# Unread products of the identity in two openings, and the last output pairs in front of the last row sums

**Profiler page.** One profiled execution on the slowest core, in us unless ns is written; L12 is line 12 of the kernel. 1 busy time (PEld: TensorE's weight loads), 2 busy tenths in 40 slices (PEclk: granted clock), 3 DMA queues, 4 the chain that ended last, 5 costly groups with the idle time before them and its releaser, 6 DMA issues.

```text
span 1141.2 us, 17895 instructions
## 1 busy us (share of the span) xinstructions
PE 1083.3 (95%) x5456; PEld 716.6 (63%) x5456; DVE 833.5 (73%) x1249; ACT 557.7 (49%) x816; POOL 744.9 (65%) x405
## 2 busy tenths in 40 slices
PE   3889998799999999999999999999999999999997
PEld 3889996545656565656565656565656666566554
DVE  7999985678777776777677776777677777767642
ACT  4746543345454545444544454445444545454553
POOL 3466635367766776677667766676667666867765
PEclk8999998699999999999999999999999999999998
DMA  5533236654445544554455436543654274516400
GB/s 198 187 109 115 89 111 148 139 139 98 98 105 147 116 89 103 147 116 97 98 133 124 107 82 149 121 102 75 156 120 111 56 175 104 126 44 145 101 2 19
DMA packets 86427, 128.37 MB, mean 112 GB/s; under 512 B 27498, under 2 KB 45420, under 8 KB 85872
## 3 DMA queue, kind: packets, MB, share of 16 engines
q1 hardware_dynamic: 86240, 126.81, 45.7%
q10 hardware_dynamic: 144, 1.05, 0.3%
HBM read 22.43 MB, written 16.78 MB: 34 GB/s over the span
## 4 chain that ended last, share of the span: by engine, by line
PE 76%; DVE 4%; issue 2%; DMA 1%; POOL 1%; ACT 0%; SPq 0%; DVEq 0%; POOLq 0%
PE a_bank_o L1346 20%; PE a_bank_s L1332 12%; PE a_bank_m L1307 10%; PE a_bank_s L1333 10%; PE a_bank_f L1270 8%; PE a_bank_f L89 7%; PE a_bank_d L1357 5%; PE a_bank_f L1258 2%; DVE kept_work L1117 1%; DVE a_mx L1140 1%; DVE kept_work L1132 1%; DMA a_q<-kept_qs 1%; POOL a_psum L956 0%; PE a_bank_m L1280 0%; PE a_bank_s L1280 0%
## 5 line engine op out<-in xcount | busy, mean ns | idle before, releaser
L1140 DVE TENSOR_REDUCE a_mx<-a_bank_m 128x2 f32<-128x1024 f32 x251 | 306.3, 1220 | 222.2 <-PE a_bank_m L1307 222.2
L1062 ACT ACTIVATE a_p<-a_bank_s 128x1024 f32<-128x1024 f32 x256 | 262.5, 1025 | 352.0 <-PE a_bank_s L1333 351.3
L956 POOL TENSOR_TENSOR a_psum<-a_psum,a_p 128x1024 f32<-128x1024 f32 x128 | 308.5, 2410 | 28.4 <-ACT a_p L1062 22.7
L952 POOL TENSOR_TENSOR a_psum<-a_p 128x1024 f32<-128x1024 f32 x64 | 157.2, 2456 | 243.3 <-PE a_bank_d L1357 129.9
L1346 PE MATMUL a_bank_o<-a_p,a_v 128*64 128x512 f32 x1024 | 250.7, 605 | 0.1
L1332 PE MATMUL a_bank_s<-a_q,a_k 68*128 68x512 f32 x512 | 219.2, 428 | 2.6 <-DVE a_mx L1140 1.4
L1333 PE MATMUL a_bank_s<-a_q,a_k 128*128 128x512 f32 x512 | 204.2, 399 | 0.0
L1332 PEld LDWEIGHTS a_bank_s<-a_q,a_k 68*128 68x128 f32 x512 | 97.4, 190 | 134.5 <-issue 85.4
L1307 PE MATMUL a_bank_m<-a_k,a_q 66*128 66x512 f32 x502 | 166.4, 413 | 16.0 <-DVE a_mx L1140 14.7
L1346 PEld LDWEIGHTS a_bank_o<-a_p,a_v 128*64 128x64 f32 x1024 | 63.4, 136 | 120.0 <-issue 116.9
L1307 PEld LDWEIGHTS a_bank_m<-a_k,a_q 66*128 66x128 f32 x502 | 91.0, 193 | 48.3 <-DVE a_mx L1140 25.9
(11 more groups left out here) (194 smaller groups left out, 1658.9 us busy)
## 6 DMA issues: line engine op xcount, KB each, us to landing
a_q<-kept_qs SPq DMA_DIRECT2D x128, 256.0 KB, 4.4
kept_work<-kept_qs SPq DMA_DIRECT2D x128, 128.0 KB, 2.3
a_q<-kept_qs SPq DMA_DIRECT2D x128, 128.0 KB, 2.3
a_k<-kept_work SPq DMA_DIRECT2D x96, 128.0 KB, 4.0
kept_xT<-scratch_xt SPq DMA_DIRECT2D x8, 1024.0 KB, 5.1
kept_qs<-in_x SPq DMA_DIRECT2D x8, 512.0 KB, 4.1
scratch_xt<-xTh SPq DMA_DIRECT2D x8, 512.0 KB, 4.5
scratch_xt<-xTl SPq DMA_DIRECT2D x8, 512.0 KB, 5.2
```

What stands on the lines that cost most here:

```text
L952: pool.tensor_tensor(psum[:], p[:, 0], p[:, 1], ALU.add).then_inc(psum_done, 1)
L956: pool.tensor_tensor(psum[:], psum[:], p[:, kt], ALU.add).then_inc(psum_done, 1)
L1062: act.activation(p[:, kt], bank_s[:], ACT.Exp).then_inc(exp_done, 1)
L1140: dve.tensor_reduce(mx[:, parity, 2 * i:2 * i + 2], bank[:], axis=AX.X, op=ALU.max).then_inc(max_done, 1)
```

**Old kernel.**

| what | value |
|---|---|
| median of three runs (range) | 1142.69 us (1142.44 to 1144.25) |
| the profiled execution: its own time, its span | 1142.94 us, 1141.2 us |
| mean granted TensorE clock over the span | 0.978 |
| TensorE, VectorE, GpSimd, ScalarE busy | 95%, 73%, 65%, 49% of the span |
| TensorE's clock at 10-20 us | 0.81, TensorE busy 3.27 of 10 us |
| TensorE's clock at 205-210 and 210-215 us | 0.50 and 0.50, busy 3.33 and 4.33 of 5 us |
| TensorE's clock at 215-220 and 220-225 us | 0.73 and 0.66, busy 4.23 and 4.12 of 5 us |
| TensorE's clock at 230-240 us | 1.00, busy 10.00 of 10 us |
| TensorE's clock at 1120-1130 us | 0.78, busy 6.22 of 10 us |

**Reference program.**

```python
xn = _layernorm(x)
# attention: 16 query heads, 4 key heads, head width 64, rotary embedding, ALiBi bias
attn = softmax(q @ k.T / 8 + slopes * (j - i))
a = (attn @ v).reshape(b, l, H * HD) @ Wo
# feed-forward: the half of each batch's tokens with the highest scores
top_scores, top_idx = top_k(xn @ w_router, L // 2)
f = scatter(sigmoid(top_scores) * (gelu(xn[top_idx] @ W1 + b1) @ W2 + b2))
return x + a + f
```

**Modification.** A helper `occupy` multiplies the 128x128 identity by itself into a bank that nobody reads before it is overwritten. It is called in three places on TensorE: 24 times after the first batch's transposed scores in the first half; 2 times (6 after the last) behind those of the first head's maxima that have no projection behind them; and 1, 3 and 6 times behind the first three maxima of the second head. The wait `after_values` moves ahead of the first of these. At the end, `last_output` takes the range of pairs to do: pairs 0 to 2 now stand in front of the last `row_sums`, and pair 3 stays behind it.

```diff
--- before.py
+++ after.py
@@ -89,6 +89,12 @@
             last = pe.matmul(bank[:], w[:, k, columns], xT[:, part, k], start=(i == 0), stop=(i == 3 * DK - 1))
             i += 1
     last.then_inc(done, 1)
+
+
+def occupy(pe, bank, ident, times):
+
+    for _ in range(times):
+        pe.matmul(bank[:, 0:P], ident[:], ident[:], start=True, stop=True)
 
 
 def swap_halves(sp, dst, src, done):
@@ -579,6 +585,8 @@
                     last = pe.transpose(bank_row[:, t * P:(t + 1) * P],
                                         score[:, par, t:t + 1].to_broadcast([P, P]), ident[:])
                 last.then_inc(srow_mm, 1)
+                if isinstance(f, int) and f == 0:
+                    occupy(pe, bank_y[0], ident, 24)
             if b is not None:
                 if isinstance(b, int) and b == 0:
                     pe.wait_ge(w_lo, 1)
@@ -1272,7 +1280,7 @@
                     i += 1
             last.then_inc(wo_mm, 1)
 
-        def last_output():
+        def last_output(pairs):
 
             def project_pair(pair, parts, start, stop):
                 for t in range(TT):
@@ -1282,13 +1290,17 @@
                     if stop:
                         last.then_inc(wo_mm, 1)
 
-            for pair in range(OT - 1):
-                pe.wait_ge(ol_done, PAIRS * B - OT + pair + 1)
-                project_pair(pair, ((oh, Woh), (ol, Woh), (oh, Wol)), pair == 0, False)
-            pe.wait_ge(oh_done, PAIRS * B)
-            project_pair(OT - 1, ((oh, Woh), (oh, Wol)), False, False)
-            pe.wait_ge(ol_done, PAIRS * B)
-            project_pair(OT - 1, ((ol, Woh),), False, True)
+            for pair in pairs:
+                if pair == 0:
+                    pe.wait_ge(exp_done, UNITS * STEPS)
+                if pair < OT - 1:
+                    pe.wait_ge(ol_done, PAIRS * B - OT + pair + 1)
+                    project_pair(pair, ((oh, Woh), (ol, Woh), (oh, Wol)), pair == 0, False)
+                else:
+                    pe.wait_ge(oh_done, PAIRS * B)
+                    project_pair(pair, ((oh, Woh), (oh, Wol)), False, False)
+                    pe.wait_ge(ol_done, PAIRS * B)
+                    project_pair(pair, ((ol, Woh),), False, True)
 
         def maxima(b, g, i, bank=bank_m, behind=0):
 
@@ -1369,10 +1381,13 @@
             if i in (TT, TT + 1):
                 after_query(1, i - TT)
                 queries(2, i - TT)
-        after_values(0, 1)
+            elif i > 1:
+                after_values(0, 1)
+                occupy(pe, bank_o, ident, 6 if i == UNITS - 1 else 2)
         transpose_maxima(0, 0)
         for i in range(UNITS - AHEAD):
             maxima(0, 1, i, FIRST[i % 2], 1)
+            occupy(pe, bank_o, ident, (1, 3, 6)[i])
 
         def body(b):
 
@@ -1462,8 +1477,9 @@
 
         batches(pe, body)
         weighted_values(B - 1, KV - 1, UNITS - 1)
+        last_output(range(OT - 1))
         row_sums(2 * STEPS - 1, None)
-        last_output()
+        last_output(range(OT - 1, OT))
 
 
 def build_program(nc, dram):
```

**Effect.** Slower: a run takes 0.57% more time than it did.

The changed kernel took 1150.22 us (median of 12 runs, 1146.08 to 1152.27) where the kernel before took 1142.97 us (12 runs, 1142.17 to 1147.55). The ratio is 1.0057, with a 95% interval of 1.0044 to 1.0070: slower by more than 0.2%, and outside the range that was given.

A forecast was written before the change was run, and what follows sets the result against it. It took the loop as TensorE-bound, but the first half's opening as held by VectorE and most of the second's by reductions and query rows. Sum: 1142.7 - 0.3 - 2.3 + 0.9 = 1141.0 us, range 1138.0 to 1144.0 us.

The forecast's parts named there:

- a faster TensorE there waits for VectorE: First half's opening, 20 to 30 us: VectorE is busy 9.96 of 10 us, so a higher TensorE clock gains only 0.3 us.
- The unread products buy clock and nothing else: Both openings: unread products only raise TensorE's clock, so they pay only where TensorE is the bound at 1.2 GHz.
- I count 2.3 us gained: Second half's opening: of about 8 us at the low clock, most alternates with VectorE or query rows; 2.3 us gained.
- which the TensorE-bound loop keeps: Loop after the second half's opening: bound by TensorE, it keeps the 2.3 us gained in the opening.
- At the end the move costs. I count 0.9 us lost.: End: pair 2 waits for its low part, so the row sums begin 2.6 us later or more; 0.9 us lost.
- the saving of up to 0.9 us from a higher clock: Last row sums: at the high clock they save up to 0.9 us of 1.98 us.
- the 1.2 us of slack: End, before the change: last low part ready at 1134.80 us, its products began at 1135.99 us; 1.2 us was slack.
- The way to a slower time that was named: Openings and end: clock falls despite fillers, pair 2 and row sums run low; 1145.5 us; chance of slower by over 0.2%: 0.12.

**Why the prediction was wrong.**

The forecast was 1141.0 us, gains of 0.3 us in the first half and 2.3 us in the second half's opening, less 0.9 us at the end; the kernel took 1150.22 us against 1142.97 us. Outright: the change lost in three places, in the profiled execution 3.0 us in the second half's opening, 3.1 us in the loop and 2.5 us at the end, of a span that grew by 8.6 us. By the times, the largest loss that one edit makes by itself is that of the 24 unread products (fillers) in the first half. They move TensorE's fetch of instructions onto the transfer of the first query rows that the second half's opening waits for: with these products alone the kernel was slower by 0.34% (0.13% to 0.54%), and with the fetch moved out of the way and the products kept by 0.03% (-0.19% to 0.25%).

**The first half: "a faster TensorE there waits for VectorE".** As far as the clock goes, this held. The clock at 20 to 30 us rose from 0.67 to 0.84, VectorE stayed at 9.96 of 10 us, and the half ended within 0.1 us of where it had. In three of the four traces with these products it ended within 0.4 us of that; in the one with the old end put back it ended 1.4 us later, for a reason that is not shown.

**"The unread products buy clock and nothing else": this step failed.** 24 products are also 96 instructions in front of all that follows. TensorE's instructions arrive by DMA in packets of 0.02 MB, and with 96 more in front, the packet that had come at 196 us came at 184 us. There, one of the query transfers took 10.2 us in place of 7.2 us, and the first maxima began 3.1 us later. With 96 instructions that only wait, and no product, one query transfer took 9.8 us; with the products and 60 more instructions, so that the packet came at 176 to 178 us, none took over 7.3 us. Of all eight traces, the four with a fetch at 182 to 188 us have a query transfer of 9.8 to 10.5 us, and the four with the fetch elsewhere have none over 7.3 us. In the same four, one of the four instructions that issue these transfers on SyncE took 1.8 to 2.2 us, where none took over 0.7 us in the others. Why one small packet costs a transfer on another queue 3 us is not shown.

The Trainium skill, in Runtime: NRT & Kernel Launch, section Instruction fetch mechanics, says that each engine fetches its program in 16 KiB blocks of 256 instructions by a DMA queue of its own, and that crossing a block costs "one DMA tail-bump, mostly hidden". The packets of 0.02 MB agree with it, and so does a packet that moves with the count of TensorE's instructions; "mostly hidden" does not hold for this one fetch, where the cost fell on another queue's transfer and was 3.0 us.

**"I count 2.3 us gained" in the second opening.** By themselves the unread products of the second half bring about that: the kernel with only them took 1141.39 us against 1143.87 us, a ratio of 0.9979 (0.9967 to 0.9991). That the time fits is partly luck. In the profiled execution the opening gained 1.4 us, or 2.0 us counted from its first maxima, which began 0.6 us later; the loop gave 1.7 us back, and 0.8 us came at the end, where nothing had been changed.

In the whole change the gain came too, and was lost again. At 218 us the changed kernel was level with the kernel before (217.91 against 218.03 us), although its first maxima had begun 3.1 us later. Then a second slow transfer, of query rows whose halves are swapped, took 4.34 us in place of 2.35 us, again beside a fetch of instructions; TensorE waited 4.01 us, and by 232 us the kernel was 2.97 us behind. Against the kernel with these products alone it was behind by 1.95 us at 218 us, 3.58 us right after that wait and 4.35 us at 232 us. In the two traces with a fetch at 216 to 220 us this transfer took 4.34 and 3.66 us, in the six others 2.33 to 2.36 us. It takes both sets of unread products to bring a fetch there: with the first half's alone it came at 236 us, with the second half's alone at 232 us. So the gain and the loss of the two sets do not simply add up. No run moved this fetch by itself.

**"... which the TensorE-bound loop keeps": this step failed too, in the profiled execution.** The loop keeps a delay, but it does not always keep its pace. Once per batch TensorE pauses about 1.6 us there. In the trace before, the clock fell behind none of the seven pauses; after, it fell behind two, for 1.6 us each, though the pauses themselves were equal. With the old end put back it fell behind one of seven, with the second half's products alone behind one, and with the first half's alone behind none, though the loop then also ran 3.6 us late. The fall behind the first pause stands in all three traces that have the second half's unread products and in none of the five without them, so these products may bring it about; one trace of each kernel does not settle that, and what decides is not shown. Nor is it shown how much of the 3.1 us belongs to the change, for the kernel before has slower executions too: of 31, six took 1147.2 to 1148.5 us at a mean clock of 0.974 to 0.979, and the others at most 1144.8 us at 0.978 to 0.984.

The Trainium skill, in TensorE: Matmul & The Clock Gate, Part 1, says that the gate follows how busy the array has been and that its watch runs freely and does not restart with a kernel. The unequal consequences of equal pauses in the traces fit that, but no run here tests it.

**"At the end the move costs. I count 0.9 us lost."** The mechanism was right: three of the four last pairs of the output projection now stand in front of the last row sums, and the third, pair 2, waits for its low part. Its size was off. The row sums began 3.05 us later than before, counted from the last weighted values, where 2.6 us or more was forecast; the saving of up to 0.9 us from a higher clock did not come, for TensorE stood idle for 1.91 us in front of pair 2 and the row sums took 1.97 us, as before; and of the 1.2 us of slack 0.6 us was left unused, because the products of the last pair's high part then ran at the low clock: its low part was ready at 1143.92 us and waited for them until 1144.49 us. The end cost 2.5 us in the changed kernel, 3.0 us with the new end alone, and nothing with the old end and all the unread products (16.30 us from the last weighted values to the last store, before 16.40 us).

**The way to a slower time that was named** had the clock fall in both openings in spite of the fillers and stay low through pair 2 and the row sums, and priced it at 1145.5 us. Only parts of it came. In the first opening the clock rose. In the second it was low at 190 to 200 us (0.53), but there TensorE was idle for 5.63 us because the query rows came late, which was not among the reasons, and at 205 to 220 us it was 1.00. The row sums did run low.

**What to carry to other kernels.**

Instructions that compute nothing still take room in the program: after adding some, compare in the DMA view where the fetches of instructions fell, and keep them away from a transfer that work is waiting for. Before moving work in front of a long chain, list every wait in the moved work, not only the first: two of the three output pairs moved here filled the pause, and the third waited 1.9 us and held the chain up. Where a pause of 1.6 us in a loop is sometimes followed by a fall of the clock, as here, a gain in the opening should be checked far downstream, batch by batch, and over several executions.

**What the runs showed of the hardware.**

- A fetch of 0.02 MB of instructions beside a busy DMA went with one transfer of 128 KB of query rows that took 9.8 to 10.5 us, where in the traces with the fetch elsewhere these transfers took 6.6 to 7.3 us. One of the instructions that issued them took 1.8 to 2.2 us, elsewhere at most 0.7 us.
- A wait of 3.7 us in front of the last row sums left them at 1.2 GHz (1.98 us) before the change, and the same wait left them at 2.4 GHz (1.08 us) with the second half's products alone.
- 96 instructions that only wait for what is met already delayed TensorE's first product by 2.0 us, though they stood in a pause of 9.4 us; 60 of them delayed it by nothing (9.37 us).
